# ScalarE makes the maximum of four to six of GpSimd's tiles in each step of layers 1 to 3

## The chip, the cores and the metric

One core of a Trainium2 chip. The metric is device time in microseconds (us) of one execution; the kernel before was run three times.

## The reference

Four graph-attention layers over 4096 nodes with 64 features, each followed by a residual sum and a layer norm. A layer takes a score s_i per target node and d_j per source node, forms leaky_relu(s_i + d_j), masks it with the 4096 x 4096 adjacency, takes the softmax over j and sums the source features with it:

```
e = wh1 + wh2.T
e = where(e > 0, e, alpha * e)
attention = softmax(where(adj > 0, e, -9e15), axis=1)
h = act(attention @ h);   x = layernorm(x + h)
```

Since exp(leaky_relu(s + d)) is the larger of two products of a row factor and a column factor, the kernel needs no exponential per element in layers 1 to 3. After common factors are taken out, a weight is max(r_i, q_j) * mask_ji, with a row r along the free dimension and a column q along the partitions.

## The kernel before, in words

Layer 0 runs first (to about 327 us). Layers 1 to 3 are six steps: step g is one half of the targets (2048 columns) of layer 1 + g // 2, and runs over 32 blocks b of 128 sources. For each block one tile of 128 x 2048 float32 is made and multiplied on TensorE with the block's values (`tile`, line 580, matmuls at line 599: 8 a tile in the trace). The tiles go to TensorE strictly in order of b.

Two engines make tiles. VectorE makes a tile in one instruction (line 1657: max of the row, which ScalarE has copied to PSUM in `fill`, line 935, with the column, times the mask). GpSimd takes the blocks in `POOL_B` and needs two: the maximum (`larger`, line 533), then the product with the mask in place (`masked`, line 541). Each engine has a ring of four tile buffers (`T` for VectorE, `TP` for GpSimd) and may fill a buffer again when TensorE has used the tile four before it in the same ring (semaphore `used`). GpSimd's program is a fixed order: it issues the maximum of its next tile ahead of the product of the present one.

The rest of a layer is done in the same steps by VectorE and ScalarE between the tiles: while step g makes tiles, `close(g + 1)` on ScalarE and the stages in `step(g)` on VectorE turn the sums of step g - 1 into the next features and weights. ScalarE copies the sums out of PSUM when the step has ended (`numF`, line 947); TensorE turns them (`natural`, line 624, ahead of blocks 0 and 1); VectorE divides (`invert`), adds (`add_up`), takes products and deviations; ScalarE then makes the column factors (`q_ready`), the weighted values (`vw_ready`), the row factors (`r_ready`) and the normed features (`normalise`, line 1013). `EVEN_AT` (odd g) and `ODD_AT` (even g) say after which block VectorE does each stage. Blocks 16 to 31 of an even step need `q_ready` and `vw_ready` of the half that is closed in that step. The row of the next step goes through DRAM after `turn_rows` (`rows`, on SP's queue, with the mask tiles behind it). At the end of a step ScalarE's `fill` waits for VectorE's last tile.

The semaphores that order the work around the change are `rows`, `q_ready`, `used`, `p_max` (a maximum is made), `ptiles` (a GpSimd tile is done) and `tiles`.

Of the kernel before, what the change touches and what calls it, by code (L numbers as in the profile page):

```python
# [17 lines left out]
P = 128  # L18
# [17 lines left out]
ONE = 56  # L36


EVEN_B = (2, 4, 7, 9, 12, 14, 19, 22, 26, 29)
ODD_B = (3, 6, 9, 12, 15, 18, 21, 24, 27, 30)  # L40
LAST_B = (3, 6, 9, 12, 15, 18, 21, 24, 27)
POOL_B = (EVEN_B, ODD_B, EVEN_B, ODD_B, EVEN_B, LAST_B)
BIG = 3.0e38
ODD_AT = (2, 4, 5, 7, 8, 10, 11, 13, 18, 20)
EVEN_AT = (3, 5, 7, 11, 20, 21, 22)
# [28 lines left out]
def build(nc, x, adj, ent, W0, a0, W1, a1, a2, a3, out):  # L74
# [19 lines left out]
    with ctx:  # L94
# [6 lines left out]
        def sem(name):  # L101
# [61 lines left out]
        choice = sb("choice", [P, 1], I32)  # L163

        qcol = sb("qcol", [P, 2, NB], F32)
        fst = sb("fst", [P, 10, NB], F32)
        bound = sb("bound", [P, 6, LAYERS - 1], F32)
        eps = sb("eps", [P, 1], F32)
# [88 lines left out]
        C = {n: sem(n) for n in (  # L257
            "choice", "recips", "summed", "scaled", "activated", "squared", "normed",
            "d_ready", "q_ready", "w_ready", "vw_ready", "s_ready", "r_ready", "r_turned", "r_out", "rows",
            "tiles", "ptiles", "p_max", "used", "lifted", "w_lifted", "added", "meaned", "squares", "var_ready", "products", "s_summed", "q_free", "v_ready", "filled", "row_free", "num_ok", "turned_mm", "turned_ok", "half_out") + tuple(  # L260
                f"mask{i}" for i in range(MR))}

        block = ctx.enter_context(nc.Block())
# [8 lines left out]
            return 0 if l == 0 else l % 2  # L272

        DVE_B = tuple(tuple(b for b in range(NB) if b not in blocks) for blocks in POOL_B)

        def total(g, blocks):

# [147 lines left out]
        @block.gpsimd  # L425
        def _(pool):
            def adj_load(n):
                pool.dma_start(slabs[n % NSLAB], adj_v[n]).then_inc(Z[f"adj{n % NSLAB}"], 16)  # L428

            nc.gpsimd.memset(VD[:, :, :], 0.0).then_inc(Z["zeroed"], 1)  # L430

            pool.wait_ge(loaded0, 32)
            adj_load(0)
            pool.wait_ge(entities_loaded, 16)
            for n in range(1, NSLAB):
                adj_load(n)

            def binarise0(s, k):
                n = SB * s + k

                pool.wait_ge(Z[f"adj{n % NSLAB}"], 16 * (n // NSLAB + 1))
                nc.gpsimd.tensor_scalar(N8[n % NSLAB], N16[n % NSLAB], MASK, 0.0, ALU.min, ALU.max).then_inc(Z["binned"], 1)  # L442

            def next_load(s, k):

                n = SB * s + k + NSLAB
                if n < NB:
                    pool.wait_ge(Z["turned"], 2 * (n - NSLAB + 1))
                    adj_load(n)

            def general(l):
                S = L[l]

                def load(s, half):
                    for k in range(SB):
                        pool.dma_start(nat[:, half, k, :], adj_v[s * SB + k]).then_inc(
                            S[f"landed{half}"], 16)

                load(0, 0)
                load(1, 1)  # L460
                with pool.Fori(1, NS // 2) as J:

                    pool.wait_ge(S["turned"], J * 2 * NB - NB)
                    load(J * 2, 0)
                    pool.wait_ge(S["turned"], J * 2 * NB)
                    load(J * 2 + 1, 1)

            def extremes(l):
                S = L[l]
                pool.wait_ge(S["ext_ready"], 1)  # L470
                nc.gpsimd.partition_all_reduce(exta[:, 0:2], ext[:, 0:2], P, RMAX).then_inc(S["ext_all"], 1)

            def others():
                for l in range(LAYERS):
                    extremes(l)
                    general(l)
                    pool.drain().then_inc(L[l]["left"], 1)
                    if l + 1 < LAYERS:
                        pool.wait_ge(L[l]["go"], 1)
                        pool.drain()  # L480

            pool.wait_ge(x_loaded, 16)
            nc.gpsimd.tensor_copy(h[0][:, :, 0:F], x_t).then_inc(Z["x_kept"], 1)
            pool.wait_ge(Z["squares"], 1)
            nc.gpsimd.partition_all_reduce(exta[:, 3:4], ext[:, 3:4], P, RMAX).then_inc(Z["squares_all"], 1)
            for k in range(SB):
                next_load(0, k)

            pool.wait_ge(Z["x_kept"], 1)
            pool.wait_ge(Z["x_ok"], 1)  # L490
            nc.gpsimd.tensor_tensor(tmp[:, :, 0:F], h[0][:, :, 0:F],
                                    wrow[:, 0, 0, :].unsqueeze(1).to_broadcast([P, NB, F]),
                                    ALU.mult).then_inc(Z["s_made"], 1)

            def divide0():
                B = slice(0, HB)
                A = agg[:, B, 0:F]
                pool.wait_ge(Z["inverted"], 1)
                nc.gpsimd.tensor_tensor(A, A, fst[:, 0, B].unsqueeze(2).to_broadcast([P, HB, F]), ALU.mult)
                pool.drain()  # L500
                nc.gpsimd.tensor_tensor(A, A, h[res(0)][:, B, 0:F], ALU.add)
                pool.drain()
                nc.gpsimd.tensor_scalar(tmp[:, B, 0:F], A, 0.0, -BIG, ALU.min, ALU.max)
                pool.drain().then_inc(C["recips"], 1)

            for s in range(1, NS):
                if s == NS - 1:
                    divide0()
                binarise0(s, 0)
                for k in range(1, SB):  # L510
                    binarise0(s, k)
                    if s + 1 < NS:
                        next_load(s, k - 1)
                if s + 1 < NS:
                    next_load(s, SB - 1)
            pool.drain().then_inc(Z["left"], 1)

            def larger(g, b):
                half, par = g % 2, (1 + g // 2) % 2
                q = made(g, b)[1]  # L520
                if b == POOL_B[g][0]:

                    pool.wait_ge(C["rows"], 16 * (g + 1))
                    pool.wait_ge(C["q_ready"], g // 2 * 2 + 1)
                if b == min(m for m in POOL_B[g] if m >= HB):
                    pool.wait_ge(C["q_ready"], g // 2 * 2 + 2)
                if q < TR:

                    pool.wait_ge(Z["t_used"], NT * NS - TR + q + 1)
                else:  # L530

                    pool.wait_ge(C["used"], number(q - TR, POOL_B) + 1)
                nc.gpsimd.tensor_scalar(TP[:, q % TR, :], drow[:, HALF * half:HALF * half + HALF],  # L533
                                        BIG, qcol[:, par, b:b + 1], ALU.min, ALU.max).then_inc(C["p_max"], 1)

            def masked(g, b):
                n, q = (g * NB + b) // SB, made(g, b)[1]

                pool.wait_ge(C[f"mask{n % MR}"], 16 * (n // MR + 1))
                pool.wait_ge(C["p_max"], q + 1)  # L540
                nc.gpsimd.tensor_tensor(TP[:, q % TR, :], TP[:, q % TR, :], mtile[n % MR][:, :, b % SB],  # L541
                                        ALU.mult).then_inc(C["ptiles"], 1)

            def fast():
                for g in range(STEPS):
                    blocks = POOL_B[g]
                    larger(g, blocks[0])
                    for m in range(len(blocks)):
                        if m + 1 < len(blocks):
                            larger(g, blocks[m + 1])  # L550
                        masked(g, blocks[m])

            branch(pool, fast, others)
# [343 lines left out]
        def _(act):  # L897
# [23 lines left out]
            def fill(g):  # L921
# [5 lines left out]
                for m in range(2):  # L927
# [3 lines left out]
                    if g and m == 1:  # L931
# [3 lines left out]
                    nc.scalar.activation(Wall[:, HALF // 2 * m:HALF // 2 * m + HALF // 2],  # L935
                                         drow[:, at:at + HALF // 2], ACT.Copy).then_inc(C["filled"], 1)

            def close(f):
                l, half = parts(f)
                B = slice(HB * half, HB * half + HB)  # L940
# [7 lines left out]
                                             ACT.Copy).then_inc(C["num_ok"], 1)  # L948
                if f == STEPS + 1:
                    return  # L950
                if l == 0:

                    act.wait_ge(Z["agg_ok"], NS)
# [35 lines left out]
                nc.scalar.activation(Qs[:, 0, :], fst[:, 6, B], ACT.Exp, scale=-0.5)  # L989
                nc.scalar.activation(fst[:, 7, B], fst[:, 6, B], ACT.Exp, scale=-0.5)  # L990
                act.drain().then_inc(C["squared"], 1)
                if l == LAYERS - 1:
                    normalise(f)
                    act.drain().then_inc(C["half_out"], 1)
                    return
                column_weights(f)

# [4 lines left out]
                act.drain().then_inc(C["vw_ready"], 1)  # L1002
                if half:
                    source_sums(f)
                row_weights(f)
                normalise(f)
                act.drain().then_inc(C["normed"], 1)

            def normalise(f):
                l, half = parts(f)  # L1010
# [13 lines left out]
            def column_weights(f):  # L1024
# [6 lines left out]
                    C["q_ready"], 1)  # L1031
                nc.scalar.activation(wcol[:, B], dless[:, B], ACT.Exp, scale=slope)
                act.drain().then_inc(C["w_ready"], 1)

            def row_weights(f):
                l, half = parts(f)
# [997 lines left out]
```

## Time and profile before

| | |
|---|---|
| median of 3 runs | 752.72 us (749.26 to 754.45) |
| profiled execution | 750.21 us, its span 748.4 us |
| PE, DVE, ACT, POOL busy over the span | 648.1, 612.0, 391.8, 513.4 us |
| chain that ended last, by engine | DVE 33%, PE 13%, DVEq 7%, issue 6%, ACT 2% |
| L1657, DVE's tiles | 306.7 us in 145 instructions |
| L541 and L533, POOL's products and maxima | 269.3 and 116.6 us, 59 of each |

PE is TensorE, DVE VectorE, ACT ScalarE, POOL GpSimd, PEld the weight load; a Q behind a name is that engine's sequencer. L599 is line 599. In rows of instructions the names before and after the arrow are what is written and what is read (`ring` is GpSimd's tile buffers, `nat` VectorE's tiles, `accp` the sums in PSUM, `drow` the row, `stg` the mask). Brackets at a row's end give the engine's idle time just before and what released it.

### The profile page before, as it was taken

The page shows a single profiled execution, that of the slowest core. Times are in us where ns is not written, and L with a number is a line of the kernel's source. Part 1 is how long each engine was busy: PE and PEld are TensorE (multiplying, and loading weights), DVE is VectorE, ACT ScalarE, POOL GpSimd, SP SyncE. Part 2 cuts the span into 40 slices and gives each one's busy share as a digit, 9 for nine tenths or more (in the row PEclk, how much of TensorE's full clock was granted, in tenths as well). Part 3 has the DMA queues.
Part 4 walks back from the last instruction along what each step waited for, and adds up shares of the span by engine and source line. Part 5 has one row for each costly group of instructions (what it writes and reads, how often), then busy time and mean ns, then how long its engine had stood idle before and what let it go on. Part 6 is the DMA issues. An engine that isn't in the chain of part 4 may idle for free.

```text
span 748.4 us, 9524 instructions
## 1 busy us (share of the span) xinstructions
PE 648.1 (87%) x3485; PEld 235.6 (31%) x3485; DVE 612.0 (82%) x660; ACT 391.8 (52%) x953; POOL 513.4 (69%) x189
## 2 busy tenths in 40 slices
PE   2769799999999998986999898879998897999990
PEld 1523243333433332221233222323332232233330
DVE  6868566486756698959999989899999889999966
ACT  2378697898979795842522553252144415315300
POOL 3038446443715800098799998989999998999920
PEclk9979999999999999998999999999999999999995
DMA  8998979968869220153354336225433532643301
GB/s 212 214 229 203 261 201 261 247 117 223 159 179 203 80 108 6 55 227 112 113 191 146 114 112 226 86 91 212 161 106 134 177 113 105 215 137 108 118 16 32
DMA packets 27014, 112.46 MB, mean 150 GB/s; under 512 B 7376, under 2 KB 7376, under 8 KB 15568
## 3 DMA queue, kind: packets, MB, share of 16 engines
q1 hardware_dynamic: 21840, 78.21, 29.3%
q0 software_dynamic: 4608, 33.56, 22.6%
q8 instruction: 29, 0.48, 0.2%
q14 instruction: 25, 0.20, 0.1%
q10 hardware_dynamic: 512, 0.02, 0.0%
HBM read 127.44 MB, written 17.89 MB: 194 GB/s over the span
## 4 chain that ended last, share of the span: by engine, by line
DVE 33%; PE 13%; DVEq 7%; issue 6%; ACT 2%; ACTq 0%
DVE nat L1657 23%; PE accp L599 12%; DVE ring L1939 3%; DVE tmp L1480 1%; DVEq L1482 1%; ACT nat L999 1%; DVE agg L1443 1%; DVEq L1559 1%; PE Rall L624 1%; DVE Rall L1467 1%; DVE fst L1490 1%; DVEq L1466 1%; DVEq L1442 1%; DVEq L1528 1%; DVE agg L1461 0%
## 5 line engine op out<-in xcount | busy, mean ns | idle before, releaser
L1657 DVE SCALAR_TENSOR_TENSOR nat<-Wall,qcol,stg 128x2048 f32<-128x2048 f32 (+1 forms) x145 | 306.7, 2169 | 9.8 <-issue 5.4
L599 PE MATMUL accp<-nat 128*64 128x512 f32 x1064 | 249.6, 605 | 34.0 <-DVE nat L1657 33.6
L541 POOL TENSOR_TENSOR ring<-ring,stg 128x2048 f32<-128x2048 f32 x59 | 269.3, 4569 | 0.0
L1939 DVE SCALAR_TENSOR_TENSOR ring<-accp,ccol,stg 128x512 f32<-128x512 f32 x256 | 172.6, 744 | 54.7 <-PE Wall L847 52.2
L1159 ACT ACTIVATE ring<-ring,ycol 128x512 f32<-128x512 f32 x256 | 166.2, 726 | 36.1 <-DVE ring L1939 35.5
L533 POOL TENSOR_SCALAR ring<-drow,qcol 128x2048 f32<-128x2048 f32 x59 | 116.6, 1981 | 71.3 <-DMA drow<-rowD 58.2
L599 PEld LDWEIGHTS accp<-nat 128*64 128x64 f32 x1064 | 73.8, 138 | 191.2 <-issue 126.9
L844 PE MATMUL Wall<-ring,nat 128*64 128x512 f32 x448 | 116.8, 645 | 8.2 <-ACT ring L1159 8.2
L599 PE MATMUL accp<-ring,nat 128*64 128x512 f32 x472 | 113.3, 601 | 0.0
L442 POOL TENSOR_SCALAR nat<-nat 128x4096 uint8<-128x4096 bf16 x28 | 100.7, 3611 | 0.8 <-issue 0.2
L428 POOL DMA_DIRECT2D nat<-in_adj_dram x32 | 18.3, 574 | 97.4 <-PE Rall L796 92.0
L1171 ACT ACTIVATE stg<-Rall 128x1024 uint16<-128x1024 uint16 x64 | 61.8, 1020 | 2.7 <-PE Rall L796 2.7
L847 PE MATMUL Wall<-ring,nat 128*32 128x512 f32 x448 | 61.5, 622 | 0.0
L599 PEld LDWEIGHTS accp<-ring,nat 128*64 128x64 f32 x472 | 34.6, 140 | 69.9 <-issue 69.0
L796 PE MATMUL Rall<-identf,nat 128*128 128x128 f32 x256 | 42.8, 310 | 8.8 <-ACT stg L1171 6.2
L844 PEld LDWEIGHTS Wall<-ring,nat 128*64 128x64 f32 x448 | 28.9, 143 | 61.1 <-issue 48.5
L935 ACT ACTIVATE Wall<-drow 128x1024 f32<-128x1024 f32 x12 | 12.3, 1027 | 65.8 <-DVE nat L1657 65.3
L796 PEld LDWEIGHTS Rall<-identf,nat 128*128 128x128 f32 x256 | 34.1, 199 | 35.0 <-issue 25.6
L1013 ACT ACTIVATE h<-agg,fst 128x64 f32<-128x64 f32 x96 | 23.6, 334 | 10.7 <-DVEq L1539 10.2
L1925 DVE SCALAR_TENSOR_TENSOR accp<-accp,lev,drow 128x512 f32<-128x512 f32 x8 | 6.1, 759 | 24.2 <-PE accp L826 23.7
L999 ACT ACTIVATE nat<-agg,fst 128x63 f32<-128x63 f32 x80 | 19.6, 334 | 9.4 <-DVEq L1549 9.4
L847 PEld LDWEIGHTS Wall<-ring,nat 128*32 128x32 f32 x448 | 8.9, 109 | 49.1 <-issue 49.1
(207 smaller groups left out, 455.9 us busy)
## 6 DMA issues: line engine op xcount, KB each, us to landing
stg<-maskT SPq DMA_DIRECT2D x48, 1024.0 KB, 4.8
nat<-in_adj_dram POOLq DMA_DIRECT2D x32, 1024.0 KB, 11.1
maskT<-stg SPq DMA_DIRECT2D x8, 2048.0 KB, 15.1
drow<-rowD SPq DMA_DIRECT2D x6, 1024.0 KB, 4.8
drow<-rowD SPq DMA_DIRECT2D x1, 1536.0 KB, 13.1
ring<-n_L_gnn_entity_embs_dram SPq DMA_DIRECT2D x1, 1024.0 KB, 5.4
ring<-in_x_dram SPq DMA_DIRECT2D x1, 1024.0 KB, 11.4
out_dram<-h SPq DMA_DIRECT2D x2, 512.0 KB, 4.1
```

The costliest lines, as they stand in the source:

```text
L442: nc.gpsimd.tensor_scalar(N8[n % NSLAB], N16[n % NSLAB], MASK, 0.0, ALU.min, ALU.max).then_inc(Z["binned"], 1)
L533: nc.gpsimd.tensor_scalar(TP[:, q % TR, :], drow[:, HALF * half:HALF * half + HALF], BIG, qcol[:, par, b:b + 1], ALU.min, ALU.max).then_in ...
L541: nc.gpsimd.tensor_tensor(TP[:, q % TR, :], TP[:, q % TR, :], mtile[n % MR][:, :, b % SB], ALU.mult).then_inc(C["ptiles"], 1)
L599: mm = nc.tensor.matmul(accp[c // 2][a:a + F, :], values[:, b, :], t[:, CW * c:CW * c + CW], start=(b == 0), stop=(b == NB - 1))
L796: mm = nc.tensor.transpose(rowp[m][:, P * t:P * t + P], NW[(SB * s + k) % NSLAB][:, SB * m + t, :], identf[:, :])
L844: nc.tensor.matmul(num[a:a + F, :], VW[0][:, SB * t + k, :], exps[:, n % 4, k, :], start=(t == 0 and k < 2), stop=(t == NT - 1 and k >= 2))
L847: mm = nc.tensor.matmul(den[32 * k:32 * k + 32, :], VD[:, SB * t + k, :], exps[:, n % 4, k, :], start=(t == 0), stop=(t == NT - 1))
L999: blocks(half, lambda b: nc.scalar.activation(VW[(l + 1) % 2][:, b, 0:F - 1], agg[:, b, 0:F - 1], ACT.Copy, scale=fst[:, 5, b]))
L1159: e = nc.scalar.activation(exps[:, n % 4, k, :], exps[:, n % 4, k, :], ACT.Exp, bias=ycol[:, b:b + 1]).then_inc(Z["e_full"], 1)
L1171: nc.scalar.activation(MW[s % 2][:, SB * m:SB * m + SB, 2 * P * k:2 * P * k + 2 * P], rowp[m][:, :].bitcast(U16).rearrange("p (t i) -> p t ...
L1657: e = v.scalar_tensor_tensor(out=T[:, d % TR, i], in0=Wall[:, i], scalar=qcol[:, par, b:b + 1], in1=mtile[n % MR][:, i, b % SB], op0=ALU.m ...
L1939: v.scalar_tensor_tensor(out=exps[:, n % 4, k, :], in0=accp[0][:, :], scalar=ccol[:, b:b + 1], in1=M8[s % 2][:, t, :, k], op0=ALU.max, op1 ...
```

## The change

GpSimd gets 11 blocks a step where it had 10 (10 in the last, where it had 9), spread differently. Of these, ScalarE makes the maximum of some, as relu(r - q) and then + q in place, in four places of its program: AHEAD (the next step's first tile, at the end of `close`), START (right after the sums' copies), MIDDLE and END (after `normalise`). GpSimd makes only the product of those, behind a new semaphore `a_max`. ScalarE also writes -q after each `column_weights`.

```
+EVEN_B = (2, 4, 7, 9, 12, 14, 17, 20, 23, 26, 29)
+ODD_B = (2, 5, 8, 11, 14, 17, 20, 23, 25, 28, 30)
+LAST_B = (2, 5, 8, 11, 14, 17, 20, 23, 26, 28)
+AHEAD_B = ((), (2,), (), (2,), (), (2,))
+START_B = ((), (5, 8), (4,), (5, 8), (4,), (5, 8))
+MIDDLE_B = ((20,), (23,), (20,), (23,), (20,), (20,))
+END_B = ((26, 29), (28, 30), (26, 29), (28, 30), (26, 29), (26, 28))
...
                 pool.wait_ge(C[f"mask{n % MR}"], 16 * (n // MR + 1))
-                pool.wait_ge(C["p_max"], q + 1)
+                pool.wait_ge(C["a_max" if b in ACT_MAX[g] else "p_max"], maxima_to(g, b))
...
                 for g in range(STEPS):
                     blocks = POOL_B[g]
-                    larger(g, blocks[0])
+                    if blocks[0] in POOL_MAX[g]:
+                        larger(g, blocks[0])
                     for m in range(len(blocks)):
-                        if m + 1 < len(blocks):
+                        if m + 1 < len(blocks) and blocks[m + 1] in POOL_MAX[g]:
                             larger(g, blocks[m + 1])
                         masked(g, blocks[m])
...
+            def maxima(g, blocks):
+                half, par = g % 2, (1 + g // 2) % 2
+                for b in blocks:
+                    q = made(g, b)[1]
+                    act.wait_ge(C["rows"], 16 * (g + 1))
+                    if q < TR:
+                        act.wait_ge(Z["t_used"], NT * NS - TR + q + 1)
+                    else:
+                        act.wait_ge(C["used"], number(q - TR, POOL_B) + 1)
+                    nc.scalar.activation(TP[:, q % TR, :], drow[:, HALF * half:HALF * half + HALF], ACT.Relu,
+                                         bias=qneg[:, par, b:b + 1])
+                    act.drain()
+                    nc.scalar.activation(TP[:, q % TR, :], TP[:, q % TR, :], ACT.Identity,
+                                         bias=qcol[:, par, b:b + 1]).then_inc(C["a_max"], 1)
...
             def close(f):
                 ...
+                maxima(f - 1, START_B[f - 1])
...
                 act.drain().then_inc(C["squared"], 1)
+                if half == 0:
+                    maxima(f - 1, MIDDLE_B[f - 1])
                 if l == LAYERS - 1:
                     normalise(f)
                     act.drain().then_inc(C["half_out"], 1)
+                    maxima(f - 1, END_B[f - 1])
                     return
                 column_weights(f)
...
                 if half:
                     source_sums(f)
+                    maxima(f - 1, MIDDLE_B[f - 1])
                 row_weights(f)
                 normalise(f)
                 act.drain().then_inc(C["normed"], 1)
+                maxima(f - 1, END_B[f - 1])
+                maxima(f, AHEAD_B[f])
```

## Rows read from the trace of the kernel before

**Rows 1.** Windows: length, busy us of PE, PEld, DVE, ACT, POOL, granted clock, DMA, GB/s

```profile
400.00:468.00 68.00, 59.89 (x290) 20.69 (x288) 63.12 (x47) 29.19 (x129) 65.63 (x21) 1.00 0.41 147
338.00:345.00 7.00, 6.37 (x16) 1.86 (x18) 6.68 (x6) 2.37 (x3) 7.00 (x3) 0.52 0.42 150
668.00:728.00 60.00, 58.41 (x288) 21.14 (x288) 53.99 (x35) 17.27 (x73) 48.25 (x15) 1.00 0.25 83
```

**Rows 2.** Waits, 300 to 760 us: who waited for whom, total us, times, longest

```profile
PE accp L599 <- DVE nat L1657: 33.6, 23, 3.4
PEld accp L599 <- POOL ring L541: 0.9, 3, 0.3
```

**Rows 3.** Timeline of ACT, the copies that close each step: start, us, instruction, idle before

```profile
400.42 1.08 ACT L947 ACTIVATE numF<-accp 128x512 f32<-128x512 f32 x2 [2.21 <-PE accp L599]
...
467.84 1.09 ACT L947 ACTIVATE numF<-accp 128x512 f32<-128x512 f32 x2 [3.29 <-PE accp L599]
...
535.60 1.08 ACT L947 ACTIVATE numF<-accp 128x512 f32<-128x512 f32 x2 [2.39 <-PE accp L599]
...
601.13 1.09 ACT L947 ACTIVATE numF<-accp 128x512 f32<-128x512 f32 x2 [3.29 <-PE accp L599]
...
667.69 1.09 ACT L947 ACTIVATE numF<-accp 128x512 f32<-128x512 f32 x2 [2.21 <-PE accp L599]
...
727.52 1.08 ACT L947 ACTIVATE numF<-accp 128x512 f32<-128x512 f32 x2 [18.63 <-PE accp L599]
```

**Rows 4.** Timeline of PE, tiles of step 5: blocks 1, 2 and blocks 28 to 31

```profile
674.04 3.65 PE L599 MATMUL accp<-nat 128*64 128x512 f32 x16
...
720.44 7.04 PE L599 MATMUL accp<-nat 128*64 128x512 f32 x32
```

**Rows 5.** Timeline of PE: a VectorE tile late in step 0, block 23 in step 1

```profile
338.63 3.68 PE L599 MATMUL accp<-nat 128*64 128x512 f32 x8 [3.37 <-DVE nat L1657]
...
452.12 1.94 PE L599 MATMUL accp<-nat 128*64 128x512 f32 x8 [2.66 <-DVE nat L1657]
```

**Rows 6.** Timeline of PE: blocks 11 and 14 of step 2, block 14 of step 4

```profile
497.58 3.01 PE L599 MATMUL accp<-nat 128*64 128x512 f32 x8 [2.09 <-DVE nat L1657]
...
504.48 1.89 PE L599 MATMUL accp<-ring,nat 128*64 128x512 f32 x8
...
635.05 1.89 PE L599 MATMUL accp<-ring,nat 128*64 128x512 f32 x8
```

**Rows 7.** Timeline of POOL in step 1: a maximum, a product, the next maximum; the step's end

```profile
412.25 1.97 POOL L533 TENSOR_SCALAR ring<-drow,qcol 128x2048 f32<-128x2048 f32 x1 [0.27 <-PE accp L599]
414.19 4.55 POOL L541 TENSOR_TENSOR ring<-ring,stg 128x2048 f32<-128x2048 f32 x1
418.73 1.96 POOL L533 TENSOR_SCALAR ring<-drow,qcol 128x2048 f32<-128x2048 f32 x1
...
457.72 3.92 POOL L533 TENSOR_SCALAR ring<-drow,qcol 128x2048 f32<-128x2048 f32 x2 [2.10 <-DMA drow<-rowD]
```

**Rows 8.** Groups of ACT instructions by shape, 300 to 760 us: busy us, mean ns, idle before

```profile
L1159 ACT ACTIVATE ring<-ring,ycol 128x512 f32<-128x512 f32 x28 | 18.2, 714 | 4.7 <-DVE ring L1939 4.6
L935 ACT ACTIVATE Wall<-drow 128x1024 f32<-128x1024 f32 x12 | 12.3, 1027 | 65.8 <-DVE nat L1657 65.3
L947 ACT ACTIVATE numF<-accp 128x512 f32<-128x512 f32 x12 | 6.5, 594 | 32.0 <-PE accp L599 32.0
L958 ACT ACTIVATE tmp<-agg 128x1024 f32<-128x1024 f32 x3 | 3.2, 1061 | 20.1 <-DVEq L1447 15.2 <-DVEq L1432 4.9
```

**Rows 9.** Timeline of ACT: close of step 1, `normalise` of steps 1 and 3

```profile
410.93 1.06 ACT L958 ACTIVATE tmp<-agg 128x1024 f32<-128x1024 f32 x1 [9.42 <-DVEq L1447]
...
449.42 3.93 ACT L1013 ACTIVATE h<-agg,fst 128x64 f32<-128x64 f32 x16
...
582.71 3.94 ACT L1013 ACTIVATE h<-agg,fst 128x64 f32<-128x64 f32 x16
```

**Rows 10.** Timeline of DVE in step 1: six tiles in a row

```profile
428.79 13.64 DVE L1657 SCALAR_TENSOR_TENSOR nat<-Wall,qcol,stg 128x2048 f32<-128x2048 f32 x6 [0.23 <-issue]
```

More of the change, by code:

```diff
@@ L36 @@
 ONE = 56
-EVEN_B = (2, 4, 7, 9, 12, 14, 19, 22, 26, 29)
-ODD_B = (3, 6, 9, 12, 15, 18, 21, 24, 27, 30)
-LAST_B = (3, 6, 9, 12, 15, 18, 21, 24, 27)
+EVEN_B = (2, 4, 7, 9, 12, 14, 17, 20, 23, 26, 29)
+ODD_B = (2, 5, 8, 11, 14, 17, 20, 23, 25, 28, 30)
+LAST_B = (2, 5, 8, 11, 14, 17, 20, 23, 26, 28)
 POOL_B = (EVEN_B, ODD_B, EVEN_B, ODD_B, EVEN_B, LAST_B)
+AHEAD_B = ((), (2,), (), (2,), (), (2,))
+START_B = ((), (5, 8), (4,), (5, 8), (4,), (5, 8))
+MIDDLE_B = ((20,), (23,), (20,), (23,), (20,), (20,))
+END_B = ((26, 29), (28, 30), (26, 29), (28, 30), (26, 29), (26, 28))
 BIG = 3.0e38
@@ L165, in build @@
         qcol = sb("qcol", [P, 2, NB], F32)
+        qneg = sb("qneg", [P, 2, NB], F32)
         fst = sb("fst", [P, 10, NB], F32)
@@ L259, in build @@
             "d_ready", "q_ready", "w_ready", "vw_ready", "s_ready", "r_ready", "r_turned", "r_out", "rows",
-            "tiles", "ptiles", "p_max", "used", "lifted", "w_lifted", "added", "meaned", "squares", "var_ready", "products", "s_summed", "q_free", "v_ready", "filled", "row_free", "num_ok", "turned_mm", "turned_ok", "half_out") + tuple(
+            "tiles", "ptiles", "p_max", "a_max", "used", "lifted", "w_lifted", "added", "meaned", "squares", "var_ready", "products", "s_summed", "q_free", "v_ready", "filled", "row_free", "num_ok", "turned_mm", "turned_ok", "half_out") + tuple(
                 f"mask{i}" for i in range(MR))}
@@ L274, in build, with maxima_to @@
         DVE_B = tuple(tuple(b for b in range(NB) if b not in blocks) for blocks in POOL_B)
+        ACT_MAX = tuple(a + b + c + d for a, b, c, d in zip(AHEAD_B, START_B, MIDDLE_B, END_B))
+        POOL_MAX = tuple(tuple(b for b in blocks if b not in own) for blocks, own in zip(POOL_B, ACT_MAX))
+        def maxima_to(g, b):
+            blocks = ACT_MAX if b in ACT_MAX[g] else POOL_MAX
+            return total(g, blocks) + sum(1 for m in blocks[g] if m <= b)
         def total(g, blocks):
@@ L520, in larger @@
                 q = made(g, b)[1]
-                if b == POOL_B[g][0]:
+                if b == POOL_MAX[g][0]:
                     pool.wait_ge(C["rows"], 16 * (g + 1))
                     pool.wait_ge(C["q_ready"], g // 2 * 2 + 1)
-                if b == min(m for m in POOL_B[g] if m >= HB):
+                if b == min(m for m in POOL_MAX[g] if m >= HB):
                     pool.wait_ge(C["q_ready"], g // 2 * 2 + 2)
@@ L1033, in column_weights @@
                 act.drain().then_inc(C["w_ready"], 1)
+                nc.scalar.activation(qneg[:, (l + 1) % 2, B], qcol[:, (l + 1) % 2, B], ACT.Copy, scale=-1.0)
             def row_weights(f):
```

## The prediction, made before the changed kernel ran

> **What bounds the kernel now.** The work of the change lies in the six steps, so I read the steps and not the shares of the whole span. The windows by step come first: in step 1 PE, DVE and POOL are all busy for 60 to 66 of 68 us, in step 5, where VectorE has fewer stages to do, PE alone fills the 60 us [rows 1]. Three engines thus lie within a few us of each other, and a gain on one is soon stopped by the next. The waits say who is late today: TensorE's matmuls wait for VectorE's tiles for 33.6 us, and its weight loads for GpSimd's 0.9 us in all [rows 2]. The copies of the sums mark the steps' ends; their distances are 67.42, 67.76, 65.53, 66.56 and 59.83 us for steps 1 to 5 [rows 3]. I call the start of such a copy E.
>
> TensorE's own floor is read in step 5, which has no wait for a tile: from block 1 to block 28 are 27 tiles in 46.40 us, 1.72 us a tile, at a granted clock of 1.00 [rows 1, 4]. So a step can hardly be under some 60 us, and what lies above it (6 to 8 us a step) is all that can be had. In an even step it lies in the first half: in step 2 TensorE waits for block 11, and from there runs without a gap to the end [rows 6]. EVEN_B's blocks below 16 don't change, so VectorE's order up to there doesn't either, and an even step gains nothing from the tile that VectorE loses in its second half. In an odd step the last wait is at block 23, 2.66 us [rows 5], and VectorE has a tile of 2.27 us [rows 10] less ahead of it. Only the odd steps 1 and 3 can gain; step 5 is TensorE's already.
>
> What hides GpSimd today is its lead: it was at the maxima of step 2 at 457.72, ten us before step 1 ended [rows 3, 7].
>
> **The change, part by part.** *VectorE* loses six tiles, one a step. By the above this is worth nothing in steps 0, 2, 4 and 5 but some tenths (I take 0.2 in step 0), and up to 4 us in an odd step, if the others follow.
>
> *ScalarE's two passes.* The trace has no activation of 2048 columns. From 512 to 1024 columns the copies grow from 594 to 1027 ns, 433 per 512; a pass over SBUF with a bias per partition takes 714 for 512 [rows 8]; that gives 0.714 + 3 x 0.433 = 2.01 us a pass, which I take, since it is nearest in operands. Below stands 0.594 + 3 x 0.433 = 1.89, above twice the 1.061 of the 1024-column relu, 2.12, and far above four times 0.714, 2.86 [rows 8]. A maximum is two passes, 4.0 us (7.6% of a step, where GpSimd needs 1.94 [rows 7]). The Trainium skill (ScalarE: Activation LUTs, What ACT_TABLE_LOAD costs) gives about 280 ns + 0.833 ns a column for such an activation; an estimate from it is 1.99 us a pass, by which the sum would be about 0.3 us less.
>
> Relu, identity and copy already run between ScalarE's exponentials, and the trace has table loads only at the logarithm and the exponential after it, so I add none. The five copies of -q are 128 x 16 elements each, in ScalarE's wait for `v_ready`; nothing, or 0.2 us each if that wait is gone.
>
> *START.* In an odd step two maxima (8.0 us) go where ScalarE waited 9.42 us [rows 9], so the close is not delayed. But they begin only at E + 1.1, behind the copies of the sums [rows 3], and in GpSimd's order the product of block 5 stands behind them. GpSimd, which today goes on into the next step, makes the product of block 2 and then sits until E + 5.1. Its lead is gone, and from there its order can be counted, with 1.94 for a maximum and 4.54 for a product [rows 7]. Ends of the products, from E: block 5 at 9.65, then a maximum and a product (6.48) for each of 8, 11, 14 and 17: 16.1, 22.6, 29.1, 35.6; 20 at 40.1 (no maximum ahead of it, 23 is ScalarE's); 23 at 46.6, 25 at 51.1. If ScalarE's maxima were ready, 28 would end at 55.7 and 30 at 60.2, and the step (two tiles more on TensorE, 3.4, and its tail 0.15) at 63.8. That is GpSimd's own bound of an odd step: 3.6 under step 1's 67.42 and 1.7 under step 3's 65.53.
>
> *END.* They are not ready. In an odd step 28 and 30 stand behind `normalise`, which began at E + 49.0 in step 1 and E + 47.1 in step 3 and took 3.93 [rows 3, 9]. It comes earlier by what VectorE gains: VectorE enters the step some 2 us ahead (a tile less in the second half of the even step), has a tile less before the deviations and one more, block 21, between them and the value weights, which gives that tile back. I take 2.1 in step 1 and 1.5 in step 3, where the earlier entry is partly spent on waiting for the sums. Step 1: `normalise` ends at 50.8, maximum of 28 at 54.8, its product at 59.4, that of 30 at 63.9, the step at 67.5 against 67.42: +0.1. Step 3: 49.5, 53.5, 58.1, 62.6, 66.2 against 65.53: +0.7. GpSimd sits 3 to 4 us before block 28 and TensorE waits there about 3 us, in place of the 2.66 at block 23.
>
> *Even steps.* GpSimd comes from the product of 30 at E - 3.6. Then: maximum 2, product 2 at 2.9, maximum 7, product 4 (its maximum by START at 5.1) at 9.65, and by 6.48: 7 at 16.1, 9 at 22.6, 12 at 29.1, 14 at 35.6; 17 at 40.1, 20 at 46.6, 23, 26, 29 by 4.54 to 60.2. TensorE took block 14 at E + 36.6 in step 2 and E + 33.9 in step 4 [rows 3, 6]. Step 2 just fits (nothing). In step 4 block 14 is 1.7 late, after which block 20 (35.6 + 6 x 1.72 = 45.9) is 0.7 late, and 12 tiles from 46.6 end at 67.4 against 66.56: +0.8. MIDDLE's block 20 and END's 26 and 29 are made well ahead there.
>
> *Step 5* has 10 products where it had 9: 17 at 33.6, 20 at 40.1, and 12 tiles from there end at 60.9 against 59.83: +1.0.
>
> *Queues.* SP's mask loads wait for both engines' tiles of a group four groups back; a GpSimd tile some us later still leaves a load more than ten tiles of TensorE time, so nothing; a late one would show as a wait for the mask. `rows` is unchanged. Behind END's maxima on ScalarE is `fill`, which waited for VectorE's last tile anyway.
>
> **Sum:** -0.2 + 0.1 + 0 + 0.7 + 0.8 + 1.0 = +2.4 us against the profiled execution, 750.21 to 752.6. The median of the runs is 2.5 above the profiled one, so 755.1. The same rows with 1.89 or 2.12 a pass move it by about 1 us either way (two passes ahead of block 5, two ahead of block 28). The ScalarE page of the Trainium skill (Rules for kernel authors) would have relu, max and add on VectorE and not on ScalarE; by that rule the six tiles had better stayed, and the sum would be 0. The rows agree as to the price (4.0 us a maximum against 2.27 for a whole VectorE tile), and disagree that it matters by itself, as ScalarE is idle for over half a step [rows 1]; it matters where a product waits behind it.
>
> **Rivals.** (a) END is not late: `normalise` comes 4 us earlier than I think, and GpSimd's own order decides. Then steps 1 and 3 give 3.6 and 1.7: -0.2 - 3.6 - 1.7 + 0.8 + 1.0 = -3.7, 749.0. For it speaks that VectorE loses a tile ahead of the deviations; against it that block 21 returns it.
> (b) VectorE's tiles set every step, and GpSimd keeps up: 2.27 in each of steps 0 to 4, -11.3, 741.4. For it speaks VectorE's 33% of the chain; against it the gapless second half of step 2 and the count of GpSimd's order.
> (c) Slower: the new wait at block 28 drops TensorE's clock. A wait of 3.37 us in step 0 was followed by a tile of 3.68 us instead of 1.9, in a stretch whose granted clock is 0.52 (the 1.2 GHz level), and one of 2.09 by a tile of 3.01, but one of 2.66 by 1.94 [rows 1, 5, 6]. The new one is about 3 us, right between. If it drops, the two last tiles of steps 1 and 3 cost 3 us more together in each, and the late blocks 14 and 20 of step 4 as much: +8 on the sum, 763.
> (d) Slower: a pass costs the far bound, 2.86. That is 1.7 for START and 1.7 for END's first in steps 1 and 3, and 1.7 in steps 4 and 5: +10, 765.
>
> **The numbers.** The forecast has 0.45, (a) 0.17, (b) 0.10, (c) 0.20, (d) 0.08. A measurement tells 1% from no change, 7.5 us. The forecast and (a) are within it; (b) is faster; (c) and (d) are slower. Faster 0.10, same 0.62, slower 0.28. The range goes from (a) less the passes' 1 us, with 1 us for the spread of the runs, 747, to (c) with 1 us, 764; it leaves out (b) and (d), 0.18.
>
> **What would show it.** In the profile after, TensorE's wait for POOL's line 541 goes from 0.9 to some 10 us, and for VectorE's falls by 8 to 10; GpSimd sits 7 to 8 us before block 5 in odd steps and 3 to 4 before block 28; the activations of 2048 columns take about 2.0 us; odd steps are 66 to 68 us long, step 5 61. I am wrong if the odd steps come to 64 us or under (a), if an even step gains 2 us (b), or if the granted clock of an odd step falls under 1.00 (c).

## The result and the profile after

The changed kernel takes 757.14 us (median of 9 runs, 753.97 to 762.01) where the kernel before takes 749.95 us (9 runs): a ratio of 1.0084, 95% interval 1.0058 to 1.011. That is 0.8% slower, inside the range of the prediction (747 to 764), and on the side that it forecast.

The profiled execution took 759.45 us (span 757.8) against 750.21. Where the 9.24 us lie is read from the copies that close the steps; these are the rows of the changed kernel that answer to [rows 3] (start, us, instruction, idle before):

```profile
404.23 1.08 ACT L979 ACTIVATE numF<-accp 128x512 f32<-128x512 f32 x2 [4.66 <-PE accp L613]
...
473.04 1.08 ACT L979 ACTIVATE numF<-accp 128x512 f32<-128x512 f32 x2 [7.15 <-PE accp L613]
...
540.82 1.09 ACT L979 ACTIVATE numF<-accp 128x512 f32<-128x512 f32 x2 [4.68 <-PE accp L613]
...
608.56 1.08 ACT L979 ACTIVATE numF<-accp 128x512 f32<-128x512 f32 x2 [7.77 <-PE accp L613]
...
676.10 1.09 ACT L979 ACTIVATE numF<-accp 128x512 f32<-128x512 f32 x2 [5.45 <-PE accp L613]
...
737.27 1.08 ACT L979 ACTIVATE numF<-accp 128x512 f32<-128x512 f32 x2 [15.43 <-PE accp L613]
```

| | before | forecast change | after | measured change |
|---|---|---|---|---|
| step 1 | 67.42 | +0.1 | 68.81 | +1.39 |
| step 2 | 67.76 | 0 | 67.78 | +0.02 |
| step 3 | 65.53 | +0.7 | 67.74 | +2.21 |
| step 4 | 66.56 | +0.8 | 67.54 | +0.98 |
| step 5 | 59.83 | +1.0 | 61.17 | +1.34 |
| steps 1 to 5 | 327.10 | +2.6 | 333.04 | +5.94 |

The other 3.3 us lie outside these steps. Step 0 itself is 0.2 us longer (forecast 0.2 shorter), but its first tile starts at 331.48 here and at 327.86 before; layer 0, ahead of it, is untouched, and in a second profile of the same changed kernel it starts at 326.79, so this part varies between executions. The 5.94 us of the steps are 0.8% of 750, which is the ratio of the runs. So the steps' lengths are what is compared from here on.

How the wait moved: these are TensorE's waits in the changed kernel, 404 to 738 us (who waited for whom: total us, times, longest).

```profile
PEld accp L613 <- POOL ring L554: 29.4, 28, 4.0
PE accp L613 <- DVE nat L1697: 16.5, 11, 2.6
PE accp L613 <- POOL ring L554: 11.6, 11, 3.1
```

The first row is the weight loads, which wait for the same tiles, in part while earlier matmuls still run; it is not added. In the same five steps of the kernel before (400 to 728 us), the matmuls waited 23.2 us for VectorE and not at all for GpSimd:

```profile
PE accp L599 <- DVE nat L1657: 23.2, 15, 2.7
```

VectorE's tiles are 6.7 us less late, GpSimd's 11.6 us more. Which tiles these are stands in GpSimd's own timeline, of which these are the rows with idle time before them in steps 1 and 3 (start, us, instruction, idle before):

```profile
409.42 4.59 POOL L554 TENSOR_TENSOR ring<-ring,stg 128x2048 f32<-128x2048 f32 x1 [7.95 <-ACT ring L967]
...
460.20 9.08 POOL L554 TENSOR_TENSOR ring<-ring,stg 128x2048 f32<-128x2048 f32 x2 [4.78 <-ACT ring L967]
...
546.01 4.59 POOL L554 TENSOR_TENSOR ring<-ring,stg 128x2048 f32<-128x2048 f32 x1 [7.95 <-ACT ring L967]
...
595.11 9.06 POOL L554 TENSOR_TENSOR ring<-ring,stg 128x2048 f32<-128x2048 f32 x2 [3.09 <-ACT ring L967]
```

In both steps GpSimd sits 7.95 us ahead of block 5's product, for START, and 3.1 to 4.8 us ahead of block 28's, for END (step 5 has the wait for START and none for END). L967 is ScalarE's second pass. On TensorE this arrives as waits at blocks 28 and 30 of step 1, in place of the 2.66 us at block 23 of [rows 5]:

```profile
464.82 1.94 PE L613 MATMUL accp<-ring,nat 128*64 128x512 f32 x8 [3.08 <-POOL ring L554]
...
469.34 1.94 PE L613 MATMUL accp<-ring,nat 128*64 128x512 f32 x8 [0.86 <-POOL ring L554]
```

The chain that ended step 1, in order of time, shows the whole way from VectorE to the step's end (start, us, what):

```profile
443.60 0.23 DVE dless L1576
...
444.94 2.35 DVE nat L1697
...
447.44 1.54 ACT nat L1035 x6
...
451.57 0.22 ACT rcol L1080
...
451.89 1.30 ACT h L1052 x5
...
453.44 2.38 ACT h L1052 x10
...
455.98 2.01 ACT ring L964
...
458.06 2.01 ACT ring L967
...
460.20 3.88 POOL ring L554
...
464.71 4.58 POOL ring L554
...
469.34 3.68 PE accp L613 x16
473.04 0.61 ACT numF L979
```

VectorE's deviations, its tile of block 21 (2.35 us), the weighted values, the row factors, `normalise` (L1052, 3.9 us), the two passes of block 28, two products, two tiles, and the next copies. Not every link is needed by the next. By the code, the first pass of block 28 reads the row and -q, and its buffer is free when TensorE has used block 17's tile (begun at 440.51); -q was written at 444.32 to 444.54, 11.4 us before that pass began:

```profile
444.32 0.22 ACT L1073 ACTIVATE qneg<-qcol 128x16 f32<-128x16 f32 x1
```

What lies between merely stands ahead of it in ScalarE's order: the wait for VectorE's tile, the weighted values, the row factors and `normalise`. The tile and `normalise` are taken out of the way below; no run moved the maximum ahead of the weighted values.

### The profile page after: what moved, and what is told of

Its sections match the earlier page's. It is cut to its first block, busy times and chain, and to the rows that moved or that the text cites. A ratio compares the mean times of both kernels' runs of the same rounds, so it can differ in the third digit from the quotient of the medians.

```text
span 757.8 us, 9629 instructions
## 1 busy us (share of the span) xinstructions
PE 651.1 (86%) x3485; PEld 234.8 (31%) x3485; DVE 600.3 (79%) x654; ACT 505.8 (67%) x1017; POOL 496.1 (65%) x172
## 4 chain that ended last, share of the span: by engine, by line
PE 29%; DVE 14%; ACT 10%; issue 8%; POOL 7%; DVEq 3%; ACTq 0%; POOLq 0%
PE accp L613 19%; DVE nat L1697 7%; POOL ring L554 5%; PE Wall L858 2%; PE Rall L858 2%; POOL ring L546 2%; ACT nat L1035 2%; PE Rall L638 2%; ACT ring L1199 2%; DVE ring L1979 2%; ACT ring L967 1%; ACT ring L964 1%; PE Wall L861 1%; PE Rall L861 1%; ACT tmp L1059 1%
## 5 line engine op out<-in xcount | busy, mean ns | idle before, releaser
L554 POOL TENSOR_TENSOR ring<-ring,stg 128x2048 f32<-128x2048 f32 x65 | 295.8, 4567 | 35.6 <-ACT ring L967 35.3
L1697 DVE SCALAR_TENSOR_TENSOR nat<-Wall,qcol,stg 128x2048 f32<-128x2048 f32 (+1 forms) x139 | 293.6, 2161 | 14.5 <-issue 4.7
L613 PE MATMUL accp<-nat 128*64 128x512 f32 x1016 | 237.6, 603 | 28.0 <-DVE nat L1697 26.5
L613 PE MATMUL accp<-ring,nat 128*64 128x512 f32 x520 | 126.3, 607 | 13.1 <-POOL ring L554 13.1
L858 PE MATMUL Wall<-ring,nat 128*64 128x512 f32 x448 | 119.1, 656 | 8.2 <-ACT ring L1199 8.2
L613 PEld LDWEIGHTS accp<-nat 128*64 128x64 f32 x1016 | 71.0, 138 | 176.4 <-issue 127.4
L546 POOL TENSOR_SCALAR ring<-drow,qcol 128x2048 f32<-128x2048 f32 x36 | 71.1, 1976 | 63.0 <-DMA drow<-rowD 55.5
L967 ACT ACTIVATE ring<-ring,qcol 128x2048 f32<-128x2048 f32 x29 | 58.1, 2005 | 2.1
L964 ACT ACTIVATE ring<-drow,qneg 128x2048 f32<-128x2048 f32 x29 | 57.9, 1997 | 1.9 <-issue 1.9
L979 ACT ACTIVATE numF<-accp 128x512 f32<-128x512 f32 x12 | 6.5, 594 | 45.1 <-PE accp L613 45.1
L1052 ACT ACTIVATE h<-agg,fst 128x64 f32<-128x64 f32 x96 | 23.6, 334 | 4.2 <-DVEq L1579 3.7
```

Source lines behind the costliest of these rows:

```text
L613: mm = nc.tensor.matmul(accp[c // 2][a:a + F, :], values[:, b, :], t[:, CW * c:CW * c + CW], start=(b == 0), stop=(b == NB - 1))
L858: nc.tensor.matmul(num[a:a + F, :], VW[0][:, SB * t + k, :], exps[:, n % 4, k, :], start=(t == 0 and k < 2), stop=(t == NT - 1 and k >= 2))
L964: nc.scalar.activation(TP[:, q % TR, :], drow[:, HALF * half:HALF * half + HALF], ACT.Relu, bias=qneg[:, par, b:b + 1])
L967: nc.scalar.activation(TP[:, q % TR, :], TP[:, q % TR, :], ACT.Identity, bias=qcol[:, par, b:b + 1]).then_inc(C["a_max"], 1)
L1697: e = v.scalar_tensor_tensor(out=T[:, d % TR, i], in0=Wall[:, i], scalar=qcol[:, par, b:b + 1], in1=mtile[n % MR][:, i, b % SB], op0=ALU.m ...
```

## The experiments

All ratios are to the kernel before on the same chip; the changed kernel has 1.0084. Theory L is the prediction's: END's maximum is late because of what stands ahead of it on ScalarE and VectorE. Lengths of steps come from each run's profile.

**END ahead of `normalise` in odd steps.**

```
                 row_weights(f)
+                if half == 0:
+                    maxima(f - 1, END_B[f - 1])
                 normalise(f)
                 act.drain().then_inc(C["normed"], 1)
-                maxima(f - 1, END_B[f - 1])
+                if half:
+                    maxima(f - 1, END_B[f - 1])
```

> The changed kernel, but in odd steps ScalarE makes END's maxima (blocks 28 and 30) ahead of normalise instead of behind it. Theory L (the product of 28 is late because its maximum stands behind normalise, 3.9 us): GpSimd's idle time ahead of block 28 (4.78 us in step 1, 3.09 in step 3) goes to 1 us or less, steps 1 and 3 fall from 68.8 and 67.7 to about 64.9 and 64 us, steps 2, 4, 5 stay, and the time is 0.99 to 1.00 of the kernel before (it was 1.008). Rival S (the lost lead alone decides: products 5 to 25 in GpSimd's own order): TensorE waits for 28 nearly as long, steps 1 and 3 fall by under 1.5 us, ratio over 1.004. Rival V (VectorE's tiles decide): no step moves by 1 us.

Measured: 748.08 us, ratio 0.9961 (0.994 to 0.9982). Steps 1 to 5: 64.80, 67.77, 64.04, 67.53, 61.14. Steps 1 and 3 lose 4.0 and 3.7 us, no other step moves by 0.05. GpSimd's timeline of step 1, the product of block 28, has 0.77 where it had 4.78:

```profile
403.68 4.60 POOL L554 TENSOR_TENSOR ring<-ring,stg 128x2048 f32<-128x2048 f32 x1 [7.94 <-ACT ring L967]
...
450.43 9.10 POOL L554 TENSOR_TENSOR ring<-ring,stg 128x2048 f32<-128x2048 f32 x2 [0.77 <-ACT ring L967]
```

The place of END is the cause of the loss in steps 1 and 3: one call moved turns the 0.8% loss into a gain of 0.4%. Rivals S and V are out.

**No START in odd steps.**

```
-START_B = ((), (5, 8), (4,), (5, 8), (4,), (5, 8))
+START_B = ((), (), (4,), (), (4,), ())
```

> The changed kernel, but with no START in odd steps: GpSimd makes the maxima of blocks 5 and 8 itself and need not wait for the copies of the sums. Theory L: GpSimd's 7.95 us of idle time ahead of block 5 is gone, but in steps 1 and 3 it only waits longer ahead of block 28 (8 to 9 us), so these stay at 67 to 69 us; step 5, where END is not late, falls from 61.2 to about 60; ratio 1.005 to 1.008. Rival S: steps 1 and 3 fall by 4 us each, ratio 0.996 to 0.999.

Measured: 753.85 us, ratio 1.0042 (1.0017 to 1.0067), lower than expected by a little. Steps: 69.05, 67.79, 67.73, 67.52, 59.07. Steps 1 to 4 stay within 0.25 us; step 5 falls by 2.1 us (expected 1.2), to 0.76 us under the kernel before. There TensorE waited at the start of step 5 for VectorE's division, as it turned the second half of the sums; in this run that wait is gone:

```profile
672.53 1.58 PE L624 MATMUL Rall<-EF,numF 64*128 64x65 f32 x16 [0.72 <-DVEq L1445]
```

In steps 1 and 3 GpSimd no longer sits before block 5, and sits 8.88 and 7.20 us before block 28:

```profile
455.22 9.05 POOL L554 TENSOR_TENSOR ring<-ring,stg 128x2048 f32<-128x2048 f32 x2 [8.88 <-ACT ring L967]
...
590.37 9.06 POOL L554 TENSOR_TENSOR ring<-ring,stg 128x2048 f32<-128x2048 f32 x2 [7.20 <-ACT ring L967]
```

The lost lead alone costs steps 1 and 3 nothing as long as END is later still; it is the whole loss of step 5.

**Both, and block 28's maximum back to GpSimd in steps 1 and 3.**

```
+START_B = ((), (), (4,), (), (4,), ())
+END_B = ((26, 29), (30,), (26, 29), (30,), (26, 29), (26, 28))
...
+                if half == 0:
+                    maxima(f - 1, END_B[f - 1])
                 normalise(f)
...
```

> Both: no START in odd steps, END ahead of normalise in odd steps, and in steps 1 and 3 only block 30 is left to END (GpSimd makes the maximum of 28 itself). Theory L: no wait of TensorE for GpSimd over 1 us in odd steps; steps 1 and 3 at 64 to 65 us, set by VectorE's tiles; step 4 no longer late at block 14 (66 to 66.5), step 5 at 60; in sum 4 to 6 us under the kernel before, ratio 0.992 to 0.995. If the lost lead counted for nothing (only END's place does) it equals the run with END alone moved.

Measured: 744.99 us, ratio 0.9925 (0.9899 to 0.995). Steps: 64.43, 67.77, 62.74, 67.57, 59.07. Step 1 is as expected. Steps 3 and 5 came out below what was expected (64 to 65, and 60), and step 4 stays at 67.57 (expected 66 to 66.5). There the even step's START is still in place: GpSimd sits 1.11 us before block 4, TensorE waits 0.50 at block 20.

**No maximum on ScalarE, 11 tiles for GpSimd.** The four lists of ScalarE's blocks are empty.

> The changed blocks, 11 a step for GpSimd, but all maxima made by GpSimd. GpSimd then needs 11 x 6.48 = 71.3 us a step. Theory L (GpSimd's order is the bound as soon as it has 11 tiles, and ScalarE's maxima relieve it): steps 1 to 4 come to 71 us or a little more, the step 5 to 65, TensorE's waits go to POOL's products; ratio about 1.03 (770 to 778 us). Rival V (VectorE's tiles set the steps and GpSimd has room for 11): ratio under 1.00.

Measured: 774.92 us, ratio 1.0323 (1.0274 to 1.0372). Steps: 68.80, 73.45, 68.76, 73.44, 65.75; a pair is 142.2, which is 2 x 11 x 6.46 (expected was 71 or a little more in each step; they alternate). GpSimd is busy all the time; the windows of steps 1 and 2 (length, busy us of PE, PEld, DVE, ACT, POOL, granted clock, DMA, GB/s):

```profile
403.00:472.00 69.00, 61.26 (x290) 21.03 (x288) 57.80 (x45) 29.30 (x130) 69.00 (x22) 0.98 0.38 136
472.00:545.00 73.00, 62.00 (x288) 20.54 (x288) 63.17 (x48) 22.37 (x82) 73.00 (x24) 0.98 0.39 132
```

So an eleventh tile can't be had without help, and ScalarE's maxima do give it: the changed kernel is 2.3% faster than this one.

**Both edits with the blocks of before** (10 a step, ScalarE makes 3 to 4 of their maxima).

```
+EVEN_B = (2, 4, 7, 9, 12, 14, 19, 22, 26, 29)
+ODD_B = (3, 6, 9, 12, 15, 18, 21, 24, 27, 30)
+LAST_B = (3, 6, 9, 12, 15, 18, 21, 24, 27)
+AHEAD_B = ((), (3,), (), (3,), (), (3,))
+MIDDLE_B = ((22,), (24,), (22,), (24,), (22,), (21,))
+END_B = ((26, 29), (30,), (26, 29), (30,), (26, 29), (27,))
...
```

> The kernel with both edits (no START in odd steps, END ahead of normalise there), but with the blocks of before: 10 a step for GpSimd, 9 in the last; ScalarE still makes the maxima of 3 to 4 of them a step. Theory L (the gain of both edits comes from the tile that VectorE loses; the maxima on ScalarE only make room for it at GpSimd): VectorE has 22 tiles again, steps 1 and 3 return to 67.4 and 65.5 us, ratio 0.998 to 1.002. Rival G (the gain comes from GpSimd's relief as such): the ratio stays at 0.992 to 0.995.

Measured: 752.07 us, ratio 1.0015 (0.9986 to 1.0044). Steps: 67.23, 67.58, 67.26, 66.82, 59.58. The gain of 0.75% is gone, and the odd steps have VectorE's waits again, as at block 23 of step 3:

```profile
586.05 3.48 PE L613 MATMUL accp<-nat 128*64 128x512 f32 x8 [2.65 <-DVE nat L1700]
```

Relief of GpSimd with VectorE's tiles as they were is worth nothing. That it pays by the tile that VectorE loses fits the waits, but this run puts back the places of the blocks together with their number, and no run kept the one and changed the other. Step 3 came out at 67.26 and not at the 65.5 expected: after the same wait of 2.65 us that the kernel before has there, this tile took 3.48 us where it took 1.94.

**Second profiles of the two kernels.**

> The kernel before, unchanged, for a second profile. Every profile of a kernel with the changed blocks shows step 4 at 67.5 us, each with a slow pair of tiles after a wait of 2.3 to 2.6 us for VectorE, and the changed one reached step 0 some 3.6 us later, which no edit touches. If the 3.6 us are a matter of the execution, the start of step 0 varies by that much between profiles of one kernel. If the slow tiles of step 4 belong to the change, step 4 is again 66.6 us here without slow tiles; if they fall by chance, it may show 67.5.

> The changed kernel, unchanged, for a second profile: steps 1, 3 and 5 again at 68.8, 67.7 and 61.2 us within 0.3 (they are set by fixed durations); the start of step 0 at 326 to 331 us (at 331 again, if code added to the kernel delays layer 0).

Measured: the kernel before has 67.42, 67.76, 65.54, 66.56, 59.84 again, equal to 0.01 us, with step 0 starting at 328.71. The changed one has 70.65, 67.78, 67.14, 67.54, 61.18, with step 0 at 326.79. Expected within 0.3 were steps 1, 3 and 5; only step 5 is. What differs is TensorE's clock behind the late block 28. In this second profile of the changed kernel step 1 reads

```profile
460.14 3.68 PE L613 MATMUL accp<-ring,nat 128*64 128x512 f32 x8 [3.08 <-POOL ring L554]
463.60 3.12 PE L613 MATMUL accp<-nat 128*64 128x512 f32 x8
```

after a wait of 3.08 us as in the first, where the tile took 1.94. The first profile had the slow tiles in step 3 instead; its windows behind block 28 of steps 1 and 3 have a granted clock of 1.00 and 0.68 (2.4 GHz throughout, and in part 1.2):

```profile
464.80:468.40 3.60, 3.58 (x16) 1.06 (x16) 3.32 (x3) 1.09 (x2) 3.60 (x1) 1.00 0.00 0
599.70:605.00 5.30, 5.27 (x18) 1.67 (x20) 4.73 (x3) 1.09 (x2) 5.30 (x2) 0.68 0.04 15
```

Step 4 of the kernel before has no slow tiles in either profile; the eight profiles with 11 blocks and maxima on ScalarE all have some at block 8 or 11 (why is open). The length does not hang on them: in the seven with START's block 4, TensorE takes block 20 at E + 46.65 to 46.70, behind GpSimd's product, and from there runs without a gap. Step 4 is 67.54 in both profiles of the changed kernel, but by different ways: in the first a slow pair of tiles at block 11 hides that block 14 is late; in the second block 14 waits 1.55 us and block 20 0.51:

```profile
640.76 1.94 PE L613 MATMUL accp<-ring,nat 128*64 128x512 f32 x8 [1.55 <-POOL ring L554]
...
651.79 1.94 PE L613 MATMUL accp<-ring,nat 128*64 128x512 f32 x8 [0.51 <-POOL ring L554]
```

**The changed kernel with the value weights ahead of block 21** (and nothing else).

```
-EVEN_AT = (3, 5, 7, 11, 20, 21, 22)
+EVEN_AT = (3, 5, 7, 11, 20, 20, 22)
```

> The changed kernel with one number of EVEN_AT changed: in odd steps VectorE makes the value weights right after the deviations (after block 20) and not behind its tile of block 21. Theory L (END's lateness is handed down from VectorE's order: block 21 stands between the deviations and the value weights): normalise and END come 2 to 2.4 us earlier, GpSimd's idle time ahead of block 28 falls by as much, steps 1 and 3 fall by 1.5 to 2.4 us each, ratio 1.001 to 1.004 (the changed kernel has 1.008). If ScalarE's own work ahead of END and not VectorE's order sets its time, steps 1 and 3 stay within 0.5.

Measured: 752.06 us, ratio 1.0013 (0.9992 to 1.0035). Steps: 66.50, 67.79, 64.84, 67.53, 61.17: steps 1 and 3 fall by 2.3 and 2.9 (expected 1.5 to 2.4; against the second profile of the changed kernel, which has no slow tiles in step 3, it is 2.3 there too), and GpSimd's idle time before block 28 goes from 4.78 to 2.43 in step 1:

```profile
455.85 9.11 POOL L554 TENSOR_TENSOR ring<-ring,stg 128x2048 f32<-128x2048 f32 x2 [2.43 <-ACT ring L967]
```

That is the tile of block 21, 2.35 us. The lateness is handed down from VectorE's order.

**Both edits, and no START in even steps either.** START_B is empty throughout.

> The kernel with both edits (0.9925 of before), and START taken out of the even steps too: GpSimd makes the maximum of block 4 itself. If START's block 4 holds step 4 (GpSimd sits 1.1 to 2.9 us before it, TensorE waits 0.5 at block 20), step 4 falls from 67.6 to 66.6 and step 2 stays: ratio 0.991. If VectorE's closing stages in the first half hold the even steps, steps 2 and 4 stay within 0.3: ratio 0.992 to 0.993.

Measured: 745.59 us, ratio 0.9933 (0.991 to 0.9956). Steps: 64.43, 67.78, 62.73, 68.05, 59.07. Step 4 does not fall, it rises by 0.5, so neither of the two expectations holds for it. GpSimd never sits in that step now, and TensorE takes block 20 at E + 47.18 where it was E + 46.67: with or without START's block 4, GpSimd's own count of work up to block 20 holds step 4. In step 2 GpSimd gains the time and loses it again in front of block 20's product, whose maximum ScalarE makes in MIDDLE:

```profile
508.25 18.21 POOL L554 TENSOR_TENSOR ring<-ring,stg 128x2048 f32<-128x2048 f32 x4 [1.41 <-ACT ring L967]
```

TensorE takes block 20 of step 2 at E + 46.91, as in the changed kernel (46.92). MIDDLE's maximum holds step 2; no run here moved it.

**Both edits and the value weights ahead of block 21.**

> The kernel with both edits and the value weights ahead of block 21. There VectorE still sits 1.9 us before it turns the rows and TensorE 0.7 and 1.0 us before VectorE's tiles 22 and 24. Theory L: the 1.9 us go, steps 1 and 3 fall by 0.5 to 1 us each, ratio about 0.990 to 0.991. If odd steps are by now at GpSimd's own pace (65.5 us of work a step), they stay: ratio 0.992 to 0.993.

Measured: 741.79 us, ratio 0.9887 (0.985 to 0.9923): faster than both kernels. Steps: 63.20, 67.79, 61.89, 67.56, 59.07. Against the kernel with both edits, steps 1 and 3 fall by another 1.2 and 0.9 us (expected 0.5 to 1 each). All that is left of VectorE's lateness in step 1 are waits at blocks 12 and 13 and two short ones:

```profile
426.43 1.94 PE L613 MATMUL accp<-nat 128*64 128x512 f32 x8 [2.42 <-DVE nat L1700]
428.68 1.94 PE L613 MATMUL accp<-nat 128*64 128x512 f32 x8 [0.32 <-DVE nat L1700]
442.82 1.94 PE L613 MATMUL accp<-nat 128*64 128x512 f32 x8 [0.18 <-DVE nat L1700]
445.08 1.94 PE L613 MATMUL accp<-nat 128*64 128x512 f32 x8 [0.32 <-DVE nat L1700]
```

## Why the prediction was right, step by step

*The total.* The change came out on the forecast side and within the range, but the sum, +2.4 us, was too small: the steps grew by 5.9 us and the medians of nine runs differ by 7.2. That 755.1 lies near 757.14 is in part luck. The 2.5 us by which the prediction put the median above the profiled execution came from three runs of the kernel before (752.72); the median of nine is 749.95, 0.3 below it.

*VectorE's lost tile.* Forecast: nothing in steps 2, 4 and 5 but some tenths, up to 4 us in an odd step if the others follow. Shown: with END moved steps 1 and 3 came to 64.80 and 64.04, with all edits to 63.20 and 61.89, 4.2 and 3.6 us less than before. In step 5 the tile is worth 0.76 us (the run without START in odd steps).

*Step 2* was forecast unchanged, and is (+0.02), but that is luck, and not because GpSimd just keeps up. In the kernel before, blocks 11 and 12 ran slow, 3.01 [rows 6] and 2.56 us (2.96 and 2.61 in its second profile), which is why TensorE came to block 14 only at E + 36.64. In the changed kernel they took 1.94 and 1.89, and TensorE waited for GpSimd at blocks 14 and 20 instead:

```profile
500.38 2.56 PE L599 MATMUL accp<-ring,nat 128*64 128x512 f32 x8
```

```profile
508.70 1.94 PE L613 MATMUL accp<-ring,nat 128*64 128x512 f32 x8 [0.55 <-POOL ring L554]
...
519.96 1.94 PE L613 MATMUL accp<-ring,nat 128*64 128x512 f32 x8 [0.73 <-POOL ring L554]
```

The first row is the kernel before, the other two the changed one. Block 20 begins at E + 46.94 and E + 46.92, and from there both run without a gap. By the changed kernel's pace block 14 could have begun at E + 34.93; so the slow tiles cost about 1.7 us before (an estimate from these rows), and the waits take as much after.

*ScalarE's passes.* Forecast 2.01 us each; there are 29 maxima (3 in step 0, 4 in steps 2 and 4, 6 in steps 1, 3 and 5). These are the groups of the changed kernel, by shape (busy us, mean ns, idle before):

```profile
L967 ACT ACTIVATE ring<-ring,qcol 128x2048 f32<-128x2048 f32 x29 | 58.1, 2005 | 2.1
L964 ACT ACTIVATE ring<-drow,qneg 128x2048 f32<-128x2048 f32 x29 | 57.9, 1997 | 1.9 <-issue 1.9
```

The Trainium skill's price (ScalarE: Activation LUTs, What ACT_TABLE_LOAD costs), 1.99 us by its figures, agrees. Rival (d), 2.86, is out.

*START and the lead.* Forecast: product 5 ends at E + 9.65; it ended at 414.0, E + 9.8. Idle time 7 to 8 us, measured 7.95. It costs about what was forecast in step 5 (+1.0, measured +1.34). In step 4 the forecast length was 67.4, measured 67.54, and the second profile shows its reason as named, block 14 late by 1.55 (forecast 1.7).

*END* is the mis-sized term, +0.1 and +0.7 against +1.39 and +2.21. The mechanism was as forecast: idle before block 28, about 3 us of waiting on TensorE. In step 1 `normalise` began at 451.89, E + 47.66, where 46.9 was forecast: VectorE gave 1.3 us and not 2.1. The rest is small delays that I put at nothing: 0.16 us before the first pass, 0.07 between the passes, 0.13 from the second to the product. Product 28 so began at E + 55.97 and not 54.8, 1.2 of the 1.3 us missing. In step 3 it began at E + 54.29 instead of 53.5 (0.8 us), and slow tiles at a clock of 0.68 add 0.6 (67.74 against 67.14 in the second profile, which has none there).

*Rivals.* (a) did not happen, but the run with END moved is what it described: steps 1 and 3 are 2.6 and 1.5 us shorter than before, where (a) had 3.6 and 1.7. (b) fell: no even step gained. (c) happened in part, and by the sign that the prediction gave for it: the granted clock of step 3 fell under 1.00.

```profile
541.00:608.00 67.00, 61.15 (x288) 20.78 (x288) 56.92 (x44) 47.39 (x138) 58.75 (x17) 0.97 0.40 140
```

The clock fell behind block 28 in one of steps 1 and 3 in each profile of the changed kernel, and where step 1 can be compared it cost 1.84 us (70.65 against 68.81), not 3, as part of it is hidden behind the product of block 30. No 8 us came of it. The waits moved as forecast, less far: over all six steps the matmuls' wait for VectorE fell from 33.6 [rows 2] to 26.5 us, 7.1 and not 8 to 10, and for GpSimd they waited 13.1, some 10 forecast (the 0.9 that the prediction starts from are weight loads, which now wait 32.0).

Two figures of the prediction are off and bear on nothing: 4.0 us is 6% of a step of 67 us, not 7.6; and (c)'s 3 us in each of three steps make 9, not 8.

*The Trainium skill's rule* that relu, max and add belong on VectorE (same page, Rules for kernel authors) is borne out by the changed kernel as it stood (1.0084), but not once its order is mended: with the same 29 maxima on ScalarE the end moved alone gives 0.9961. What decides is what stands ahead of ScalarE's pass and which product waits behind it.

## What to carry to other kernels

An idle engine can take work off a full one, but the handed-over piece inherits that engine's queue: look at what stands ahead of it there, and move what can wait (here `normalise`, and one tile of VectorE) behind it. An engine that ran ahead loses its lead at the first hand-over that can only happen after a common event, and from then on its own count of work can be the bound (here in steps 4 and 5); count it from that event. And a step of the same length is not an unchanged step: look where its waits and slow tiles lie.

## What the runs showed that was not expected

The same wait of TensorE, 3.08 us at the same block, was followed by tiles at full speed in one execution and by tiles of 3.68 and 3.12 us in another; in the run without START in odd steps it was followed by slow tiles in steps 1 and 3 (3.26 and 3.06 us). One of 2.65 us was followed by 1.94 and 3.48 in two kernels. In these profiles such a wait brought a chance of slow tiles, not a fixed price. And the start of step 0 differs by 4.7 us between two profiles of one kernel (331.48 and 326.79), while steps without slow tiles repeat to 0.02 us: differences of a few us are to be read step by step, not off the span.
